# Two layer norms and a projection, done pair by pair inside a round instead of over all rows after it

**Trace summary.** One profiled execution on the slowest core, in us unless ns is written; L12 is line 12 of the kernel. 1 busy time (PEld: TensorE's weight loads), 2 busy tenths in 40 slices (PEclk: granted clock), 3 DMA queues, 4 the chain that ended last, 5 costly groups with the idle time before them and its releaser, 6 DMA issues.

```text
span 2705.8 us, 43495 instructions
## 1 busy us (share of the span) xinstructions
PE 2050.1 (76%) x15432; PEld 1789.2 (66%) x15432; DVE 2088.5 (77%) x3633; ACT 1864.6 (69%) x2902; POOL 718.9 (27%) x1363
## 2 busy tenths in 40 slices
PE   3569999998769994487864884885888905699988
PEld 1258877887658882276743774774777903689888
DVE  3598888888898812987798878878877254999996
ACT  3687887888657735998855896887798302566665
POOL 0143333334223201332343324333332000111110
PEclk9789999999989996699877997998899957899999
DMA  3012222232212340022211221221222352545542
GB/s 89 35 36 90 94 93 87 86 96 82 85 53 85 101 135 21 3 83 67 67 49 51 70 80 51 67 80 55 67 65 81 98 159 64 190 174 194 190 174 75
DMA packets 68043, 238.32 MB, mean 88 GB/s; under 512 B 6864, under 2 KB 44240, under 8 KB 47312
## 3 DMA queue, kind: packets, MB, share of 16 engines
q1 hardware_dynamic: 66640, 234.22, 26.1%
q10 hardware_dynamic: 1152, 1.05, 0.2%
HBM read 220.69 MB, written 14.55 MB: 87 GB/s over the span
## 4 chain that ended last, share of the span: by engine, by line
PE 32%; ACT 21%; DVE 21%; issue 11%; DVEq 9%; ACTq 4%; DMA 1%; SPq 1%; POOL 0%; POOLq 0%
PE ps_lg L1319 5%; PE ps_tp L1358 5%; DVE e_ring L1238 5%; ACT unread L680 4%; PE ps_r L1383 4%; PE ps_r L1368 4%; DVEq L1248 4%; PE ps_a L1368 4%; ACT e_ring L647 4%; PE ps_a L1383 4%; ACT at_ring L752 2%; DVEq L1044 2%; ACTq L732 2%; DVE w_buf L1113 2%; DVE xf_nat L1229 2%
## 5 line engine op out<-in xcount | busy, mean ns | idle before, releaser
L752 ACT COPY at_ring<-ps_tp 128x512 f32<-128x512 f32 x512 | 288.3, 579 | 344.7 <-PE ps_tp L1358 340.7
L1319 PE MATMUL ps_lg<-k_t,q_cur 64*128 64x512 f32 x1024 | 289.8, 689 | 270.3 <-DVE e_ring L989 254.8
L680 ACT ACTIVATE unread<-e_ring,minus,rate 128x4096 uint8<-128x4096 f32 x108 | 410.8, 3804 | 4.8 <-issue 0.3
L1358 PE MATMUL ps_tp<-ident,e_ring 128*128 128x128 f32 x1728 | 281.4, 288 | 108.5 <-ACT at_ring L752 108.5
L1319 PEld LDWEIGHTS ps_lg<-k_t,q_cur 64*128 64x128 f32 x1024 | 98.1, 206 | 374.1 <-DVE e_ring L989 256.5
L1057 DVE MAX8 cand<-w_buf 128x8 f32<-128x256 f32 x1024 | 340.1, 415 | 0.1
L1050 DVE SCALAR_TENSOR_TENSOR w_buf<-e_ring,hi 128x4096 f32<-128x4096 f32 x54 | 242.2, 4485 | 121.9 <-ACT hi L743 114.6
L989 DVE TENSOR_SCALAR_CACHE_REDUCE e_ring<-ps_lg 128x2048 f32<-128x2048 f32 x108 | 247.5, 2292 | 110.0 <-PE ps_lg L1319 103.9
L1358 PEld LDWEIGHTS ps_tp<-ident,e_ring 128*128 128x128 f32 x1728 | 206.2, 147 | 180.9 <-ACT at_ring L752 142.4
L1151 DVE SCALAR_TENSOR_TENSOR e_ring<-e_ring,vst 128x4096 f32<-128x4096 f32 x54 | 240.3, 4483 | 69.5 <-issue 69.5
L499 POOL TENSOR_SCALAR tgt<-zrow 128x1 f32<-128x1 f32 x64 | 107.4, 1678 | 698.2 <-ACT e_ring L647 572.3
(11 more groups left out here) (322 smaller groups left out, 4814.8 us busy)
## 6 DMA issues: line engine op xcount, KB each, us to landing
adj_ring<-in_adjt SPq DMA_DIRECT2D x128, 1024.0 KB, 5.1
adj_ring<-in_adj SPq DMA_DIRECT2D x16, 2048.0 KB, 7.7
e_ring<-in_adj SPq DMA_DIRECT2D x16, 2048.0 KB, 7.9
q_cur<-q_scratch SPq DMA_DIRECT2D x64, 64.0 KB, 2.7
z_scratch<-z_out SPq DMA_DIRECT2D x32, 128.0 KB, 3.6
e_ring<-z_scratch SPq DMA_DIRECT2D x2, 2048.0 KB, 16.6
x_scratch<-h_nat SPq DMA_DIRECT2D x1, 2048.0 KB, 8.6
x_scratch<-e_ring SPq DMA_DIRECT2D x1, 2048.0 KB, 13.9
```

The lines of the kernel that those rows point to most:

```text
L680: sc.activation(unread[:], exps_of(T), (ACT.Relu, ACT.Sign)[kind], bias=minus1[:], scale=rate[:, k:k + 1], accum_out=sums[:, k, kind:kind ...
L752: sc.copy(at_ring[:, i % 4, :], ps_tp[:, use % 2, :]).then_inc(tp_out, 1)
L1319: mm = t_.matmul(ps_lg[:, u, 512 * c:512 * c + 512], q_cur[rows, g % 2, P * j:P * j + P], k_t[rows, col:col + 512], start=True, stop=True)
L1358: mm = t_.transpose(bank[:, P * i:P * i + P], exps_of(T)[:, P * blk:P * blk + P], ident[:])
```

**Old kernel.**

| What | Value |
|---|---|
| median of 3 runs | 2699.44 us (2698.13 to 2701.45) |
| profiled execution: time, span | 2707.6 us, 2705.8 us |
| busy: PE, DVE, ACT, POOL | 2050.1, 2088.5, 1864.6, 718.9 us |
| round 0, steady part, 300 to 1090 us | PE 660.8, DVE 592.9, ACT 556.2 us busy of 790 |
| round 1, steady part, 1140 to 2060 us | PE 691.8, DVE 753.2, ACT 740.5, POOL 319.6 us busy of 920 |
| 2170 to 2230 us, after round 1 | PE 0.0, DVE 36.4, ACT 0.2 us busy of 60 |
| 2290 to 2706 us, graph attention | PE 360.0, DVE 375.0, ACT 252.8 us busy of 416 |

**Reference program.**

```python
h = relu(layernorm(x))
Z, Xf, Xa = 0, h, h
R = (adj + I) / rowsum(adj + I)
for n in range(2):                                   # the two rounds
    P = softmax((Xa @ W1.T @ W2.T) @ (Xa @ W3.T).T)  # 4096 x 4096
    A = P where it is among the largest that make up 0.9 of the row, else 0; rows divided by their sum
    Xf, Xa = R @ Xf, A @ Xa
    Z = Z + Xf @ U1[n].T + Xa @ U2[n].T
x = x + layernorm(h + Z) * ln_g + ln_b               # first norm of the change
h = relu(layernorm(x))                               # second norm of the change
Wh = h @ W                                           # the graph attention's projection
e = leaky_relu((Wh @ a[:128])[:, None] + (Wh @ a[128:])[None, :], 0.2)
out = x + softmax(where(adj > 0 or on the diagonal, e, -9e15)) @ Wh
```

**Change tried.** In round 1 each pair, as soon as its projection is in `z_out`, is normed (`norm_1`), scaled and added to x (`norm_2`), and its second norm is taken (`rectify`). The pair's inverse roots are done on POOL with a power and one Newton step. PE then turns the pair (`flip`) and multiplies it by the attention's weights, which carry two more columns W a (`wh`), so that both scores come out of the same product; `dst` gives the row of destination scores for the last two pairs, while that of the others is stored and read back broadcast. x, z and h2 of a pair go through DRAM in one pair's buffer. h is added in round 0, by a product with the identity, and `h` is no longer stored to DRAM. Round 1 has one more step of the pipeline. The tiles of the attention's weights use other buffers, so that the edges of tile 1 are loaded earlier.

```diff
@@ order of the ring
-            if g >= 2 and s == 5:
+            if 2 <= g < NP + 2 and s == 5:
                 yield ("norm", G - 2, 0)
-            if g >= 2 and s == 7:
+            if 2 <= g < NP + 2 and s == 7:
                 yield ("out", G - 2, 0)
...
+            if g >= 3 and n == 1 and s == 2:
+                yield ("flip", G - 3, 0)
+            if g >= 3 and n == 1 and s == 4:
+                yield ("wh", G - 3, 0)
+            if g >= NP + 1 and n == 1 and s == 4:
+                yield ("dst", G - 3, 0)
@@ sync
+                    if g >= 3 and n == 1:
+                        store_x2(g - 3)
+                        load_zx(g - 2)
                     if has_a:
                         load_adj(2 * G - 1, 0)
@@ gpsimd
+            def scale(f, ready, done):
+                pool.wait_ge(ready, f + 1)
+                pl.tensor_tensor(ln_r[:], ln_v[:], half_minus[:], ALU.pow)
+                pl.drain()
+                pl.tensor_tensor(ln_t[:], ln_r[:], ln_r[:], ALU.mult)
+                pl.drain()
+                pl.tensor_tensor(ln_t[:], ln_t[:], ln_v[:], ALU.mult)
+                pl.drain()
+                pl.tensor_scalar(ln_t[:], ln_t[:], -0.5, 1.5, ALU.mult, ALU.add)
+                pl.drain()
+                pl.tensor_tensor(ln_r[:], ln_r[:], ln_t[:], ALU.mult).then_inc(done, 1)
...
+                    if n and g >= 3:
+                        scale(g - 3, spread_2, scale_2)
...
+                    if n and g >= 2:
+                        scale(g - 2, spread_1, scale_1)
@@ scalar
+            def flip_out(G):
+                use = ring["flip", G, 0]
+                act.wait_ge(tp_full, use + 1)
+                sc.copy(xn_t[:, 0:256], ps_tp[:, use % 2, 0:256]).then_inc(tp_out, 1)
+
+            def wh_out(G):
+                use, f = ring["wh", G, 0], G % NP
+                bank = ps_tp[:, use % 2, 0:2 * D + 4].rearrange("p (j c) -> p j c", j=2)
+                act.wait_ge(tp_full, use + 1)
+                sc.copy(h2_new if f < NP - 1 else xa_nat[:, 2 * f:2 * f + 2, 0:D], bank[:, :, 0:D])
+                sc.copy(ends[:, 2 * f:2 * f + 2, :], bank[:, :, D:D + 2]).then_inc(tp_out, 1)
@@ vector
+            def spread(src, done):
+                v.tensor_reduce(ln_m[:], src, AX.X, ALU.add)
+                v.drain()
+                v.tensor_scalar(ln_m[:], ln_m[:], 1.0 / D, None, ALU.mult)
+                v.drain()
+                v.tensor_tensor(zh_in, src, ln_m[:].unsqueeze(2).to_broadcast([P, 2, D]), ALU.subtract)
+                v.drain()
+                for j in range(2):
+                    v.scalar_tensor_tensor(cand[:, j, :], zh_in[:, j, :], 1.0, zh_in[:, j, :], ALU.mult, ALU.mult,
+                                           accum_out=ln_v[:, j:j + 1])
+                v.drain()
+                v.tensor_scalar(ln_v[:], ln_v[:], 1.0 / D, LN_EPS, ALU.mult, ALU.add).then_inc(done, 1)
+
+            def norm_1(f):
+                dve.wait_ge(tp_out, ring["out", NP + f, 0] + 1)
+                dve.wait_ge(zx_load, 32 * (f + 1))
+                if f == 0:
+                    dve.wait_ge(s_gb, 32)
+                v.tensor_tensor(zh_in, zh_in, z_out[:], ALU.add)
+                v.tensor_tensor(x_in, x_in, b_sb.unsqueeze(1).to_broadcast([P, 2, D]), ALU.add)
+                v.drain()
+                spread(zh_in, spread_1)
+
+            def norm_2(f):
+                dve.wait_ge(scale_1, f + 1)
+                for j in range(2):
+                    v.scalar_tensor_tensor(zh_in[:, j, :], zh_in[:, j, :], ln_r[:, j:j + 1], g_sb, ALU.mult, ALU.mult)
+                v.drain()
+                v.tensor_tensor(x_in, x_in, zh_in, ALU.add).then_inc(x2_ready, 1)
+                v.drain()
+                spread(x_in, spread_2)
+
+            def rectify(f):
+                dve.wait_ge(scale_2, f + 1)
+                if f:
+                    dve.wait_ge(wh_store, 16 * f)
+                v.scalar_tensor_tensor(h2_new, zh_in, 0.0, ln_r[:].unsqueeze(2).to_broadcast([P, 2, D]), ALU.max, ALU.mult
+                                       ).then_inc(ln_done, 1)
...
                         if new:
                             take_in(there[0], 0)
                         under(here[0])
+                        if n and g >= 3:
+                            norm_2(g - 3)
                         if new:
                             take_in(there[0], 1)
                         nearest(here[0])
+                        if n and g >= 3:
+                            rectify(g - 3)
...
+                    if n and g >= 2:
+                        norm_1(g - 2)
-
-            dve.wait_ge(s_z0, 16)
-            dve.wait_ge(s_hh, 16)
-            v.tensor_tensor(ev[:, 4], ev[:, 4], ev[:, 3], ALU.add)
...
-            center(ev[:, 2], ev[:, 3])
-            inverse(3)
-            rectified(h_nat[:, :, 0:D], ev[:, 3]).then_inc(s_h2, 1)
@@ tensor
+                    if n == 0:
+                        t_.matmul(o, ident[:], h_nat[:, 2 * f + j, 0:D], start=False, stop=False)
```

More of the change, by code:

```diff
@@ L88, in gnn_block @@
         u2_sb = sb("u2_sb", [D, STEPS, D])
-        gw_sb = sb("gw_sb", [D, D])
+        gw_sb = sb("gw_sb", [D, D + 2])
+        ends = sb("ends", [P, NT, 2])
+        ln_m = sb("ln_m", [P, 2])
+        ln_v = sb("ln_v", [P, 2])
+        ln_r = sb("ln_r", [P, 2])
+        ln_t = sb("ln_t", [P, 2])
+        half_minus = sb("half_minus", [P, 2])
         ga_sb = sb("ga_sb", [D, 2])
@@ L175, in gnn_block @@
         unread2 = k_t[:, 0:CH].bitcast(U8)
-        ga_wide = xn_t[:, 0:P]
+        wa_wide = xf_new[:, 0, :]
+        room = k_t[:, CH:2 * CH]
+        zh_in, x_in, h2_new = (room[:, 256 * k:256 * k + 256].rearrange("p (j d) -> p j d", d=D) for k in range(3))
+        g_sb, b_sb = room[:, 768:768 + D], room[:, 768 + D:768 + 2 * D]
         o_rec, o_x2, o_out = recip, xn, z_out
@@ L228, in gnn_block @@
         adj_used = sem("adj_used")
[L229 to L232, removed]
         s_gb = sem("s_gb")
-        s_x2 = sem("s_x2")
+        wa_wide_ready = sem("wa_wide_ready")
+        zx_load = sem("zx_load")
+        spread_1, spread_2 = sem("spread_1"), sem("spread_2")
+        scale_1, scale_2 = sem("scale_1"), sem("scale_2")
+        x2_ready = sem("x2_ready")
+        ln_done = sem("ln_done")
+        ends_store = sem("ends_store")
+        d_load = sem("d_load")
+        wh_store = sem("wh_store")
+        wh_load = sem("wh_load")
         x2_store = sem("x2_store")
-        s_h2 = sem("s_h2")
         an_load = [sem("an_load0"), sem("an_load1")]
@@ L300, in gnn_block @@
                 ring["form", NP * n_ + g_, 0] = len(ring)
-            for g_ in range(NP + 2):
+            for g_ in range(NP + 2 + n_):
                 for s_ in range(16):
@@ L344, in store_q, with load_zx, store_x2, store_wh @@
                 sp.dma_start(q_dram[1, G], q_out).then_inc(q_store, 16)
+            def load_zx(f):
+                if f == 0:
+                    sp.wait_ge(lg_full, 2 * NT)
+                    sp.wait_ge(z_store, 16 * NP)
+                else:
+                    sp.wait_ge(x2_store, 16 * f)
+                    sp.wait_ge(ln_done, f)
+                sp.dma_start(zh_in, z_dram[0, f]).then_inc(zx_load, 16)
+                sp.dma_start(x_in, x_v[:, 2 * f:2 * f + 2, :]).then_inc(zx_load, 16)
+            def store_x2(f):
+                sp.wait_ge(x2_ready, f + 1)
+                sp.dma_start(x2_dram[2 * f:2 * f + 2].rearrange("t p d -> p t d"), x_in).then_inc(x2_store, 16)
+            def store_wh(f):
+                sp.wait_ge(tp_out, ring["wh", NP + f, 0] + 1)
+                sp.dma_start(z_dram[0, f], h2_new).then_inc(wh_store, 16)
+                if f < NP - 2:
+                    sp.dma_start(q_dram[0, f, 0, :].rearrange("(j p) -> p j", p=P), ends[:, 2 * f:2 * f + 2, 1],
+                                 allow_slow_non_contiguous=True).then_inc(ends_store, 16)
             def store_xf(G):
@@ L375, in _ @@
                         load_adj(2 * G - 1, 1)
-                    if g >= 2:
+                    if g >= 2 and n == 0:
                         store_z(G - 2)
-                    if g >= 2 and n == 0:
                         store_q(G - 2)
+                    if n == 1 and g == NP + 1:
+                        sp.wait_ge(tp_full, ring["turn", tile_no(1, NP - 3, 0), 7] + 1)
+                        sp.wait_ge(ends_store, 16 * (NP - 2))
+                        sp.dma_start(d_1[:, 0:FAR].rearrange("p (g i) -> p g i", i=256),
+                                     q_dram[0, 0:NP - 2, 0, :].partition_broadcast(P)).then_inc(d_load, 16)
+                    if g >= 3 and n == 1:
+                        store_wh(g - 3)
                     if has_a and G < STEPS * NP:
@@ L392, in _ @@
                         load_q(1, g)
[L394 to L409, removed]
+                    load_zx(0)
+                    sp.dma_start(g_sb, ln_g.partition_broadcast(P)).then_inc(s_gb, 16)
+                    sp.dma_start(b_sb, ln_b.partition_broadcast(P)).then_inc(s_gb, 16)
```

(116 more changed lines are left out.)

65 lines of the change are left out of this document (19 added, 46 removed).

**Forecast.** The prediction took the 131 us serial chain between the last projected pair and the graph attention as what the change removes, for 15 of 16 pairs. Sum: 2699 - 104 + 55 (round 1) + 9 (round 0) = 2659 us, range 2625 to 2692.

**Outcome.** Slower: a run takes 1.2% more time than it did.

The changed kernel takes 2733.15 us (median of 4 runs, 2730.53 to 2733.64), the kernel before 2700.36 us (4 runs, 2698.13 to 2701.45). The ratio is 1.0121, with a 95% interval of 1.0103 to 1.0138. The forecast was 2659 us.

A forecast was written before the change was run, and what follows sets the result against it.

The forecast's parts named there:

- The end of round 1: Last projected pair to graph attention: the 131 us chain shrinks to 32 us, 5 us moves ahead; gain about 104 us.
- Round 0 and the start: Round 0, PE: four more matmuls a pair cost 0.5 us, with the start of the round about 9 us in all.
- The first norm is free: Round 1, DVE: the first norm, about 2.5 us, fits into the 8.7 us wait for ACT's border.
- What round 1 pays: Round 1: some 4 us a pair, 5 or 6 where DVE alone settles rows; 13 pairs, 55 us.
- The price of the work itself: Round 1's loop: lengthened by second norm 2.7 us, rectifying 0.3 us, ACT's three copies 1.2 us; 55 us in all.
- The way to a slower kernel that was named: Whole kernel: no added work finds idle time, 128 us over 16 pairs, round 0 pays 9; 2732 us; slower 0.06.

**Why the prediction was wrong.**

**The end of round 1: right in sum.** The forecast was that some 104 us go away where 16 pairs were normed at once after the last projection (131 us with only that chain running), with 32 us staying for the last pair and 5 us of other work moved ahead. The stretch from the last pair's pass to the graph attention's first exponents fell from 229.1 to 125.8 us, by 103.2. Inside, two terms were off and cancelled, which is luck: the last pair took 16.6 us from its projection to the first exponents, not 25, and its projection came 16.4 us late (109.2 against 92.8 us after the last pair's pass), not 7. In between, DVE stood 16.9 us on the read-back of the scores before it took the last sums.

**Round 0 and the start: about half.** 9 us were forecast for four more matmul instructions a pair and the start of the round; 4.8 us were measured.

**The first norm is free: right where DVE waits.** It was placed where DVE had 8.7 us of waiting for ACT's border. With POOL taking the root earlier this wait is 5.2 us in a pair where it was 8.2, and the norm takes 2.8 us there. In 4 pairs DVE comes to this place without any wait, behind its search; the periods that hold a search grew by 5.0 to 5.9 us, as was forecast for them (5 or 6).

**What round 1 pays: wrong, and this decided the outcome.** The forecast was about 4 us a pair for the second norm, the rectifying and three copies, 55 us in all. Measured: 126 us. The failed step is that the second norm was priced as 2.7 us of DVE's work and nothing else. The wait for the inverse root that it needs was put at nothing, without a reason; POOL had been busy only a quarter of the time (718.9 of 2705.8 us). But POOL goes through its instructions in order, and the root had been put behind parts that need a rate which ACT delivers late for the pair's second tile (tile b), and behind the moments. So DVE, whose input for the root had been ready for 22 us when POOL took it up, stood 10.8 to 11.1 us in each of 8 pairs, PE stood 10.9 to 11.2 us behind it, and ACT's next exponentials started 26.2 to 27.2 us after the pair's first pass instead of 16.7.

That this is the main cause of the measured outcome is shown: with the root taken on POOL ahead of these parts, and nothing else changed, the kernel took 2650.3 us, 83 us less and 1.8% faster than the kernel before; the kernel before with that wait alone added, and nothing of the norms, took 2747.6 us, 47 us more; and the changed kernel with most arithmetic of the norms left out still took 2691.3 us, with its 110.9 us of waiting for POOL's root.

**The price of the work itself: near in size, for other reasons.** With POOL's order mended, round 1 from its first to its last pair's pass pays 47.0 us (1042.3 against 995.3 us), where 55 were forecast. But the forecast put this mostly down to DVE's second norm, which was to lengthen the loop in every pair. It didn't: in ordinary pairs ACT's exponentials then start 16.6 to 16.9 us after the first pass, as before the change, as the norm's 3.2 us fit into the slack of PE and ACT behind it. Leaving out most of the arithmetic as well gave 2628.6 us and 1024.5 us of round 1: that arithmetic is 17.8 us of it, 14.4 of them in the 4 pairs that DVE's search settles, and the other 29 us come from what surrounds it. Of these, ACT's waits for a product (`form`) that now stands between the new uses of two PSUM banks, 35.2 against 5.8 us, are the likely greater part; that is argued from the waits and from one pair's trace, and was not isolated.

**The way to a slower kernel that was named,** at 2732 us, had the time but not the mechanism. It said that none of the added work finds idle time, 128 us over 16 pairs. But moving the root alone, with all the added work left in, took 79 of the 126 us that round 1 had grown by, and leaving out most of DVE's added arithmetic took 34.6 (1121.3 against 1086.7 us). The agreement is chance.

**What to carry to other kernels.**

A helper engine that is busy a quarter of the time is not free: what counts is what stands in its order ahead of the new instruction, and on whom that waits. When work is woven into a pipeline, find for every value handed over when its input is ready, when its consumer comes, and the last thing that its engine waits for in between; a gap on the helper's timeline that ends in a wait for a third engine is where the new instruction belongs, ahead of that wait.

A wait on a loop through several engines costs its length less the slack of every engine behind it, plus what the wait slows down on the way, and the work behind the wait shares that slack. Here 8.8 us of wait cost 5.1 us a pair and 10.8 us with 3.2 us of work behind it 10.3, while in such pairs the 3.2 us of work without the wait did not delay ACT's exponentials at all. Measure the two together.

**What the runs showed of the hardware.**

The same 8 logits matmuls took 1.99 us when PE came to them busy and 3.78 us at 1916.11 us in the changed kernel, after PE had stood for 11 us. The stretches around it (busy us and instructions of PE, PEld, DVE, ACT and POOL, then the granted clock as a share of 2.4 GHz, the DMA share and GB/s):

```profile
1895.00:1905.00 10.00, 9.06 (x68) 7.45 (x68) 4.49 (x2) 9.59 (x13) 2.33 (x12) 1.00 0.32 107
1905.00:1916.00 11.00, 0.12 (x2) 0.00 (x0) 4.95 (x14) 5.38 (x15) 5.10 (x21) 0.60 0.00 1
1916.00:1920.00 4.00, 3.89 (x9) 1.36 (x10) 4.00 (x15) 0.00 (x0) 0.00 (x0) 0.50 0.00 0
```

The clock fell from 2.4 to 1.2 GHz in the 11 us in which PE stood, and these matmuls ran wholly at 1.2 GHz: 1.8 us more, on the way to ACT's exponentials. In the 8 pairs with the long wait they took 2.93 to 3.79 us, so 0.9 to 1.8 us more. The Trainium skill (TensorE: Matmul & The Clock Gate, What's actually happening) says that the throttled state is the default and that activity releases it; the trace agrees: the clock falls while PE stands, and once PE has worked again the same matmuls are back at 1.99 us (at 1926.50 us). They were as slow after a wait of 5.8 us (3.79 us in the kernel before with the wait alone). This is how a wait on DVE grows by up to 1.8 us when PE hands it on.
